# A selective scan's VectorE work regrouped: two-operand instructions one per step behind a scan, row sums ahead of it

**Profiler page.** One profiled execution on the slowest core, in us unless ns is written; L12 is line 12 of the kernel. 1 busy time (PEld: TensorE's weight loads), 2 busy tenths in 40 slices (PEclk: granted clock), 3 DMA queues, 4 the chain that ended last, 5 costly groups with the idle time before them and its releaser, 6 DMA issues. The chain is left out here.

```text
span 1889.3 us, 20341 instructions
## 1 busy us (share of the span) xinstructions
PE 1694.4 (90%) x7632; PEld 725.4 (38%) x7632; DVE 1458.1 (77%) x2014; ACT 1035.4 (55%) x1289; POOL 480.0 (25%) x273
## 2 busy tenths in 40 slices
PE   5798798898878458999999999999999879999997
PEld 2233333433333212333333333333332456666665
DVE  2979998998999387888888888888885335555555
ACT  3768577767756203666666666666667522222221
POOL 2756666866777434000000000000000100000000
PEclk9898998998998757999999999999999969999999
DMA  2000000000000132411111111111000000000000
GB/s 69 1 1 1 0 1 0 29 17 0 28 17 1 45 83 73 101 23 25 28 28 26 25 25 28 30 23 25 12 1 2 1 1 0 6 6 7 12 6 12
DMA packets 32361, 38.60 MB, mean 20 GB/s; under 512 B 7040, under 2 KB 19592, under 8 KB 32264
## 3 DMA queue, kind: packets, MB, share of 16 engines
q1 hardware_dynamic: 32264, 37.31, 9.1%
HBM read 26.94 MB, written 9.96 MB: 20 GB/s over the span
## 5 line engine op out<-in xcount | busy, mean ns | idle before, releaser
L1191 DVE TENSOR_REDUCE mpiece<-banks 128x1 f32<-128x512 f32 x1024 | 639.9, 683 | 92.8 <-PE banks L1021 89.7
L1143 ACT ACTIVATE probs<-psS 128x1024 f32<-128x1024 f32 x512 | 496.2, 1021 | 252.0 <-PE psS L1037 251.6
L1021 PE MATMUL banks<-k_stack,q_stack 96*128 96x512 bf16 x1024 | 366.1, 397 | 47.1 <-DMA k_stack<-scratch 37.0
L397 POOL TENSOR_TENSOR state<-state,cbc 128x1024 f32<-128x1024 f32 x128 | 308.9, 2419 | 165.7 <-DVE state L785 151.6
L1037 PE MATMUL psS<-q_stack,k_stack 128*128 128x512 bf16 x1024 | 305.6, 381 | 4.1 <-DMA q_stack<-m_parts 3.0
L785 DVE TENSOR_TENSOR_SCAN state<-dA,psB 128x1024 f32<-128x1024 f32 x128 | 292.7, 2287 | 4.4
L1047 PE MATMUL banks<-probs,vq 128*32 128x512 f32 x2048 | 273.3, 605 | 0.0
L501 PE MATMUL psY<-state,ident 128*128 128x512 f32 x512 | 261.5, 636 | 3.0 <-POOL state L397 2.0
L1487 ACT ACTIVATE gate<-psA 128x512 f32<-128x512 f32 x128 | 76.4, 597 | 255.5 <-PE psU L1459 255.5
L1021 PEld LDWEIGHTS banks<-k_stack,q_stack 96*128 96x128 bf16 x1024 | 81.7, 97 | 349.4 <-DVE mpiece L1191 247.0
L635 ACT ACTIVATE dA<-delta,a_neg 128x1024 f32<-128x1024 f32 x128 | 146.8, 1147 | 85.1 <-DVE state L785 84.8
(11 more groups left out here) (194 smaller groups left out, 1333.0 us busy)
## 6 DMA issues: line engine op xcount, KB each, us to landing
q_stack<-scratch SPq DMA_DIRECT2D x144, 64.0 KB
k_stack<-scratch SPq DMA_DIRECT2D x144, 64.0 KB
scratch<-parts SPq DMA_DIRECT2D x36, 128.0 KB
out<-xs SPq DMA_DIRECT2D x8, 256.0 KB, 2.3
scratch_v<-conv_w SPq DMA_DIRECT2D x6, 256.0 KB, 2.0
v_all<-scratch_v SPq DMA_DIRECT2D x3, 512.0 KB, 8.9
scratch<-probs SPq DMA_DIRECT2D x6, 256.0 KB
w<-in_w1T SPq DMA_DIRECT2D x1, 1024.0 KB, 11.5
```

The lines of the kernel that those rows point to most:

```text
L397: nc.gpsimd.tensor_tensor(state[:, j % STATES, :], state[:, j % STATES, :], cbc[:, j % CSLOTS, :], ALU.mult).then_inc(hc_ready, 1)
L1021: nc.tensor.matmul(next_slot(), q_stack[0:KM, s, h, q * P:(q + 1) * P], k_stack[0:KM, s, h, half * HB:(half + 1) * HB], start=True, stop=T ...
L1143: nc.scalar.activation(probs[:, u % 2, pair, :], psS[:, pair, :], ACT.Exp, scale=SCALE).then_inc(exp_done, 1)
L1191: nc.vector.reduce_max(mpiece[:, i % 2, n:n + 1], next_slot(), AX).then_inc(slot_emptied, 1)
```

**Old kernel.**

- median of 3 runs: 1894.87 us (1891.7 to 1899.12)
- profiled execution, its own time: 1891.12 us
- its span: 1889.3 us
- granted TensorE clock, mean: 0.938
- PE busy: 1694.4 us (90%)
- DVE busy: 1458.1 us (77%)
- ACT busy: 1035.4 us (55%)
- POOL busy: 480.0 us (25%)

**Task.**

```python
def _selective_scan(u, delta, A, B, C, D):
    dA = jnp.exp(jnp.einsum('bld,dn->lbdn', delta, A))
    dBu = jnp.einsum('bld,bln,bdl->lbdn', delta, B, u)
    Ct = jnp.transpose(C, (1, 0, 2))
    def step(carry, inp):
        a, bu, c = inp
        carry = a * carry + bu
        y = jnp.einsum('bdn,bn->bd', carry, c)
        return (carry, y)
    ...
    return y + u * D[:, None]
...
xx, res = jnp.split(x @ in_w.T, 2, axis=-1)
# causal depthwise convolution with 4 taps, bias, then silu on xx
x_dbl = jnp.einsum('bdl,kd->blk', xx, xproj_w)
delta, B, C = jnp.split(x_dbl, [DT_RANK, DT_RANK + D_STATE], axis=-1)
delta = softplus(delta @ dt_w.T + dt_b)
y = _selective_scan(xx, delta, -jnp.exp(A_log), B, C, D) * silu(res)
return y @ out_w.T
...
x = x + _layernorm(layer0(_layernorm(x)))
x = x + _layernorm(attention_and_experts(_layernorm(x)))
```

**Change tried.** VectorE's program is counted in steps instead of pairs of steps, and its other work has two places in a step: beside a scan (behind the product, ahead of the scan) and behind the scan. Row sums (`reduce_sum`) go beside; the centring, the gate's two instructions, the split and the sum for `delta` go behind, one to a step. The gate's two instructions and the three of the split stand in steps of their own, and the middle and lowest rows are copied in one instruction instead of two. The norm of a later batch's x moves by two steps. The other engines' programs keep their order, apart from the shift of that norm.

```diff
+        MIDDLE_ROWS, LOWEST_ROWS, BOTH_ROWS = slice(0, 32), slice(32, 64), slice(0, 64)
...
-        GATE, NORM_Y, NORM_F, NORM_R, SPLIT, DELTA = (8, 0), 4, 7, 9, 11, (13, 14)
+        NORM_Y, NORM_F, NORM_R, DELTA = 4, 7, 9, (13, 14)
...
+        ADD_1, GATE_1, ADD_0, GATE_0 = 1, 2, 17, 18
+        Y_MEAN, Y_CENTRE, Y_SQUARE = 9, 9, 11
+        F_MEAN, F_CENTRE, F_SQUARE = 15, 15, 17
+        R_BEGIN, R_SQUARE = 19, 21
+        SPLIT, DELTA_AT = (23, 24, 25), (27, 29)
+
         def norm_x(b):
 
-            return 10 if b < 0 else 0
+            return 10 if b < 0 else 1
...
+        def X_MEAN(b):
+
+            return 2 * norm_x(b) + 1
...
+        def X_SQUARE(b):
+
+            return 2 * norm_x(b) + 3
...
-                def centre(src):
+                def begin_norm():
 
                     nonlocal norms
                     if norms:
                         dve.wait_ge(norm_ended, norms)
                     norms += 1
-                    ch.chain(nc.vector.reduce_sum(ssum[:], src, AX))
+
+                def mean(src):
+
+                    begin_norm()
+                    nc.vector.reduce_sum(ssum[:], src, AX).then_inc(mean_ready, 1)
+
+                def centre(src, k):
+
+                    dve.wait_ge(mean_ready, k)
                     nc.vector.scalar_tensor_tensor(out=cen[:], in0=bc(ssum, QT), scalar=-1.0 / DIM, in1=src,
                                                    op0=ALU.mult, op1=ALU.add).then_inc(cen_ready, 1)
...
+                def beside_scan(s, b, before, after):
...
+                    if before and s == Y_MEAN:
                         dve.wait_ge(bank_used, emptied_by(b, OUT))
-                        centre(osb)
...
+                        mean(osb)
+                        means += 1
...
+                    if before and s == R_BEGIN:
+                        begin_norm()
                         dve.sem_inc(cen_ready, 1)
...
+                    if later < B and s == X_SQUARE(b) or before and s in (Y_SQUARE, F_SQUARE, R_SQUARE):
                         mean_square()
+
+                def behind_scan(s, b, before, after):
...
+                    if before and s == Y_CENTRE:
+                        centre(osb, means)
...
+                    if 0 <= b < B and s == ADD_0:
+                        add_du(b, 0)
...
+                    if 0 <= b < B and s == GATE_0:
+                        gate(b, 0)
...
-                            ch.chain(nc.vector.tensor_tensor(rows, rows, st, ALU.subtract))
-                            for r in (32, 64):
-                                ch.chain(nc.vector.tensor_copy(st[r:r + 32, :], rows[r:r + 32, :]))
-                            nc.vector.tensor_tensor(st[64:96, :], rows[64:96, :], st[64:96, :], ALU.subtract).then_inc(stack_ready, 1)
...
+                            nc.vector.tensor_tensor(rows[BOTH_ROWS], rows[BOTH_ROWS], st[BOTH_ROWS], ALU.subtract).then_inc(rows_ready, 1)
+                        if s == SPLIT[1]:
+                            dve.wait_ge(rows_ready, 2 * nxt + 1)
+                            nc.vector.tensor_copy(st[BOTH_ROWS], rows[BOTH_ROWS]).then_inc(rows_ready, 1)
+                        if s == SPLIT[2]:
+                            dve.wait_ge(rows_ready, 2 * nxt + 2)
+                            nc.vector.tensor_tensor(st[LOWEST_ROWS], rows[LOWEST_ROWS], st[LOWEST_ROWS], ALU.subtract).then_inc(stack_ready, 1)
...
+                    for step in range(STEPS):
+                        h, j = step // NS, b * STEPS + step
...
+                        beside_scan(step, b, b >= 1, b + 1 < B)
+                        dve.wait_ge(dBu_ready, j + 1)
...
+                        behind_scan(step, b, b >= 1, b + 1 < B)
+                add_du(B - 1, 1)
+                gate(B - 1, 1)
```

More of the change, by code:

```diff
@@ L172, in scan_layer @@
         rstd_ready = sem("a_rstd_ready")
-        vch = sem("a_vch")
+        mean_ready = sem("a_mean_ready")
+        rows_ready = sem("a_rows_ready")
         xn_ready = sem("a_xn_ready")
@@ L257, in scan_layer, with X_CENTRE @@
         LOWEST = {0: (1, 0), 1: (1, 1), 3: (1, 2), 4: (1, 3)}
-        def norm_x(b):
-            return 10 if b < 0 else 0
+        ADD_1, GATE_1, ADD_0, GATE_0 = 1, 2, 17, 18
[3 more added lines that the diff above has]
+        SPLIT, DELTA_AT = (23, 24, 25), (27, 29)
+        def norm_x(b):
+            return 10 if b < 0 else 1
+        def X_MEAN(b):
+            return 2 * norm_x(b) + 1
+        def X_CENTRE(b):
+            return 2 * norm_x(b) + 1
+        def X_SQUARE(b):
+            return 2 * norm_x(b) + 3
         def split_piece(table, n, b):
@@ L696, in constants @@
                     assert c0.n == CONST_V
-                ch = Count(dve, vch, 0)
                 norms = 0
-                def centre(src):
+                def begin_norm():
                     nonlocal norms
@@ L713, in mean_square, with add_du @@
                     nc.vector.reduce_sum(ssum2[:], sqr[:], AX).then_inc(var_ready, 1)
-                def gated(b, h):
+                def add_du(b, h):
                     dve.wait_ge(y_done, (b * NH2 + h + 1) * NS)
@@ L720, in gated, with gate @@
                                                    in1=psY[:], op0=ALU.mult, op1=ALU.add).then_inc(y_used, 1)
+                def gate(b, h):
                     dve.wait_ge(y_used, b * NH2 + h + 1)
                     nc.vector.tensor_tensor(sres[:, b % 2, h, :], xx[:, b % 2, h, :], sres[:, b % 2, h, :], ALU.mult).then_inc(yz_ready, 1)
[L724 to L732, removed]
+                means = 0
+                def beside_scan(s, b, before, after):
+                    nonlocal norms, means
+                    prev, later = b - 1, b + 2
+                    if later < B and s == X_MEAN(b):
                         if later:
@@ L736, in other_work @@
                             dve.wait_ge(x0_load, 16)
[L737 to L740, removed]
+                        mean(xs[:, later * QT:(later + 1) * QT, :])
+                        means += 1
+                    if before and s == Y_MEAN:
                         dve.wait_ge(bank_used, emptied_by(b, OUT))
-                        centre(osb)
@@ L743, in other_work @@
-                    if before and n == NORM_R:
-                        dve.wait_ge(norm_ended, norms)
-                        norms += 1
+                        mean(osb)
+                        means += 1
+                    if before and s == F_MEAN:
+                        dve.wait_ge(x1_ready, prev + 1)
+                        mean(xs[:, prev * QT:(prev + 1) * QT, :])
+                        means += 1
+                    if before and s == R_BEGIN:
+                        begin_norm()
@@ L746, in other_work @@
                         dve.sem_inc(cen_ready, 1)
[L747 to L750, removed]
+                    if later < B and s == X_SQUARE(b) or before and s in (Y_SQUARE, F_SQUARE, R_SQUARE):
                         mean_square()
+                def behind_scan(s, b, before, after):
+                    prev, nxt, later = b - 1, b + 1, b + 2
+                    if later < B and s == X_CENTRE(b):
+                        centre(xs[:, later * QT:(later + 1) * QT, :], means)
+                    if before and s == Y_CENTRE:
+                        centre(osb, means)
+                    if before and s == F_CENTRE:
+                        centre(xs[:, prev * QT:(prev + 1) * QT, :], means)
+                    if 0 <= b < B and s == ADD_0:
+                        add_du(b, 0)
+                    if before and s == ADD_1:
+                        add_du(prev, 1)
+                    if 0 <= b < B and s == GATE_0:
+                        gate(b, 0)
+                    if before and s == GATE_1:
+                        gate(prev, 1)
@@ L752, in other_work @@
                     if after:
-                        if n == SPLIT:
+                        st = stack[:, nxt % 2, :]
+                        if s == SPLIT[0]:
                             dve.wait_ge(bank_used, emptied_by(b, ROWS))
-                            st = stack[:, nxt % 2, :]
-                            ch.chain(nc.vector.tensor_tensor(rows, rows, st, ALU.subtract))
-                            for r in (32, 64):
-                                ch.chain(nc.vector.tensor_copy(st[r:r + 32, :], rows[r:r + 32, :]))
-                            nc.vector.tensor_tensor(st[64:96, :], rows[64:96, :], st[64:96, :], ALU.subtract).then_inc(stack_ready, 1)
-                        elif n in DELTA:
-                            h = DELTA.index(n)
+                            nc.vector.tensor_tensor(rows[BOTH_ROWS], rows[BOTH_ROWS], st[BOTH_ROWS], ALU.subtract).then_inc(rows_ready, 1)
@@ new lines, in behind_scan @@
+                        if s == SPLIT[1]:
[4 more added lines that the diff above has]
+                            nc.vector.tensor_tensor(st[LOWEST_ROWS], rows[LOWEST_ROWS], st[LOWEST_ROWS], ALU.subtract).then_inc(stack_ready, 1)
+                        if s in DELTA_AT:
```

(26 more changed lines are left out.)

**After the run.** Slower: a run takes 1.1% more time than it did.

The changed kernel took 1915.03 us in the median of 5 runs, against 1896.73 us for the kernel before in the same comparison: ratio 1.0106, 95% interval 1.0077 to 1.0136, slower by about 20 us. One run of each kernel was disturbed (2265.02 us of the changed one, 9343.28 us of the one before), and the ratio is that of the others and not of the two medians.

A forecast was written before the change was run, and what follows sets the result against it. VectorE was taken to bound the scan stage. Gains of 17.5 us, a loss of about 25, some 2 off psY waits and about 2 onto psB waits made about 8 us slower: 1902 us, 8 in 10 between 1888 and 1914.

The forecast's parts named there:

- What bounds the stage: Scan stage, roughly the first 600 of 1889 us: VectorE sets the pace, its work between steps adds in full.
- The loss at the sums: Eleven square sums ahead of their scan: VectorE idles 2.29 us more each for ScalarE's square, about 25 us in all.
- Waits for psB: Where convolutions keep TensorE busy, about 2 us of the gain turn into VectorE waits for psB.
- Gains: VectorE's centrings, casts and gates in the scan stage get shorter, 17.5 us in sum.
- The centrings: Seven centrings behind a scan start before GpSimd and avoid its contention: 7.4 us go.
- the casts: Six casts of the split took 10.2 us; three remain at an estimated 0.7: 8.1 us go.
- the gates: Seven gates took 12.2 us; about 2 go, since the one at step 18 now meets a norm on GpSimd.
- Waits for psY: Some 2 us of waits for psY vanish behind the idle time at the square sums.
- The rival: TensorE and ScalarE run ahead in idle stretches, later psB waits vanish, half the loss returns: about 1884 us; no separate chance.

The follow-up runs named there:

- the other four: Changed kernel, sums behind scan: 1876.02 us; kernel before, only sums moved ahead: 1926.62; changed kernel, squares one step earlier: 1880.5; sums behind, split in one step: 1877.69.

**Why the prediction missed its range, and what made the kernel slower.**

The main cause is one part of the change: VectorE's sums of the squares were moved from behind their scan to between the product and the scan of the same step, while ScalarE's squares, which feed them, kept their place. Eleven sums stood idle for 33.5 us instead of 4.7. Put back behind their scan, with all the rest of the change kept, the kernel took 1876.02 us, 0.95% faster than the kernel before; moved ahead as the only change, they made it 1.75% slower (1926.62 us).

The prediction named this cause and the direction, slower, but forecast 8 us and a range to 1914 us where 1915.03 us was measured. Step by step:

- **What bounds the stage: right.** It said that VectorE sets the pace in the scan stage and that what VectorE does between steps is added in full. Putting the sums back took away 28.5 us of waits for squares, 8.5 us of longer instructions and 5.5 us of waits for TensorE's broadcasts, and gave back 3.0 us of waits for psY, the sums of the states that the gate reads. VectorE's stretch from first product to last scan became 38.7 us shorter, and the span of the profiled execution 35.0 us (1908.3 to 1873.3).
- **The loss at the sums: right in kind, somewhat small.** It took 2.29 us for each, one scan, 25 us in all. Measured were 28.8 us more than before, 2.6 for each. In batches 1 and 2 the waits were 2.94 to 4.00 us each, where the one in batch 0 was 2.01. Ahead of these squares stood, in the timelines, 3.60 us of convolution products in front of the next broadcast on TensorE, or a TensorE at a granted clock of 0.50, or two Silus with two table loads of 1.28 us each on ScalarE; the scan no longer hid that.
- **Waits for psB: far too small, the largest miss.** psB is the B row that TensorE broadcasts for each product of VectorE. The prediction let about 2 us of the gain turn into such waits, and the measured growth was 12.3 us (22.7 to 35.0). The sums moved alone raised these waits by 10.0 us, with VectorE's work as a whole not shorter; the rest of the change without the moved sums raised them by 6.8 (22.7 to 29.5). With the sums ahead of their scan but ScalarE's squares taken a step earlier, the sums stood idle for only 4.2 us and the waits for psB were still 33.0. So 3.5 us go with the early place as such and 2.0 with the late squares, when the rest of the change is there. The timelines fit one reading: a scan that is held back holds back the broadcast and decay of later steps, which wait for it, and the idle stretch in which TensorE might catch up is also one in which it has nothing that it may do. No run shows this reading by itself.
- **Gains: too large, 17.5 us forecast, 12.0 measured.** The centrings gave 9.0 (7.4 forecast) and the casts 8.3 (8.1 forecast), both by the mechanism that was named. But the first subtraction of the split lost 4.0 and the gates 1.3, where the gates were to win 2. Two of the three subtractions took 3.21 us and three of the seven gates 2.90 to 2.92: GpSimd had begun its part of a norm late, because in its order the norm stands behind the state of the scan that the early sum delays. With the sums back behind their scan, the subtractions fell from 7.6 to 4.4 us and the gates from 13.5 to 10.0; with the sums ahead as the only change, the subtractions took 7.6 too.
- **Waits for psY: right**, 2.3 us of them vanished where about 2 were forecast.
- **The rival, that TensorE and ScalarE run ahead in the idle stretches and half the loss comes back: did not happen.** The waits for psB, which were to disappear, grew. Its price of 1884 us did not follow from its terms either: half of the 25 us taken off 1902 us gives about 1890.

The measured terms make 26.8 us, against 7.5 forecast; overlaps in the records take 3.7 of them and the time before and behind the scan stage 4.1, which leaves the 19.0 us between the two spans. The net was thus mis-sized by two effects of the early sums that the forecast had at 2 us or as a gain: the growth of the waits for psB, and a GpSimd that falls behind VectorE when a sum is taken early for nothing. The cause of psB's growth stays open in part. No kernel separated the share of TensorE's lower clock after its longer pauses. And 3.6 us of the growth lie in the first batch, where the kernel before has 12.1 us, the changed one 15.7 and the other four 12.9 to 14.8. In the kernel before and the one with 12.9 us the first product came 1 to 3 us later than in the rest, so a part of this may belong to the start of the stage and not to the change.

The rule of who waits between VectorE and GpSimd carried the gains. The Trainium skill has it in "SBUF — State Buffer", "Who interferes with whom": a VectorE instruction with two SBUF inputs contends with a GpSimd instruction that reads SBUF, and the order of issue decides which of them is blocked. The traces of the changed kernel agree: a gate's product took 1.20 us right behind a scan with GpSimd idle, and the state that GpSimd began 0.23 us later took 3.19 instead of 2.36 us; another took 2.90 us when GpSimd's scaling of a norm had begun 0.07 us before it. The same section says that on trn2 a `tensor_reduce` never contends. The kernel before agrees: a sum of squares that began 0.08 us into a GpSimd state of 2.36 us took 1.22 us, and one with GpSimd idle 1.21 us.

**What to carry to other kernels.**

When an instruction is moved earlier in one engine's order, look at what feeds it: if its producer keeps its place in another engine's order, nothing comes sooner and the consumer holds up all that stands behind it. Check the consumer as well: the early sums served a GpSimd norm that stood behind the very scan they delayed. With the feeding instruction moved ahead as well (here ScalarE's squares by one step, 1880.5 us against 1893.44 for the kernel before), or with the sums left where their input is just ready (1876.02 us), the rest of the regrouping was worth up to 1%.

**What the runs showed of the hardware.**

A TensorE pause had a price of its own here. Windows of the changed kernel in batch 1 (the field after those of PE, PEld, DVE, ACT and POOL is the granted clock as a share of full speed) and TensorE's timeline around them:

```profile
211.00:215.50 4.50, 1.69 (x5) 0.43 (x4) 4.50 (x5) 1.11 (x1) 2.12 (x2) 0.83 0.00 0
215.50:219.60 4.10, 4.10 (x7) 1.55 (x6) 4.07 (x3) 1.76 (x4) 2.71 (x2) 0.50 0.00 0
```

```profile
209.71 1.88 PE L521 MATMUL psY<-state,ident 128*128 128x512 f32 x4
214.41 1.03 PE L507 MATMUL psB<-stack,sel 96*128 96x512 bf16 x2 [2.81 <-DVE state L838]
...
216.09 3.62 PE L521 MATMUL psY<-state,ident 128*128 128x512 f32 x4
```

After 2.81 us without work the granted clock was 0.50, the lower of the two levels (1.2 instead of 2.4 GHz), and the four products into psY took 3.62 us instead of 1.88. They stand ahead of the next broadcast, on which ScalarE's copy and square depend, and the sum of the squares that followed at 223.12 us had waited 3.06 us. From 200 to 500 us the granted clock was 0.94 in the kernel before, 0.91 in the changed one and 0.95 with the sums put back behind their scan. The kernel before had such pauses too: in the same place TensorE had stood idle for 5.18 us, and four such products took 3.55 us, but VectorE was scanning meanwhile.
